# New queue orders on all engines of a gated delta-rule kernel, and the residual's product kept in PSUM

**Profiler page.** One profiled execution on the slowest core, in us unless ns is written; L12 is line 12 of the kernel. 1 busy time (PEld: TensorE's weight loads), 2 busy tenths in 40 slices (PEclk: granted clock), 3 DMA queues, 4 the chain that ended last, 5 costly groups with the idle time before them and its releaser, 6 DMA issues. The chain is left out here.

```text
span 3381.2 us, 116979 instructions
## 1 busy us (share of the span) xinstructions
PE 3202.0 (95%) x51008; PEld 2181.8 (65%) x51008; DVE 2463.0 (73%) x5802; ACT 1749.5 (52%) x3306; POOL 1094.8 (32%) x904
## 2 busy tenths in 40 slices
PE   6799999999999999999999999999999999879998
PEld 3466666666666666666666666666666666645554
DVE  6677777777777777777777777777777777645554
ACT  5455555555555555555555555555555555433332
POOL 1443443333343443333343443333343343200000
PEclk8899999999999999999999999999999999989999
DMA  5233233222333222222332223222232223200000
GB/s 144 57 53 64 47 51 52 44 63 52 53 53 68 44 50 53 58 49 52 52 68 51 46 49 62 51 49 50 53 68 53 48 47 52 56 33 25 19 19 19
DMA packets 757483, 175.67 MB, mean 52 GB/s; under 512 B 707568, under 2 KB 728432, under 8 KB 755824
## 3 DMA queue, kind: packets, MB, share of 16 engines
q1 hardware_dynamic: 756976, 168.19, 26.2%
HBM read 120.13 MB, written 39.58 MB: 47 GB/s over the span
## 5 line engine op out<-in xcount | busy, mean ns | idle before, releaser
L1257 PE MATMUL bank<-xT,w_sb 128*128 128x512 f32 x2048 | 1018.7, 621 | 9.9 <-PEq L506 5.2
L741 POOL TENSOR_TENSOR kq<-kq,product 128x510 f32<-128x510 f32 (+2 forms) x384 | 445.0, 1165 | 882.8 <-ACT kq L829 597.2
L1257 PEld LDWEIGHTS bank<-xT,w_sb 128*128 128x128 f32 x2048 | 349.5, 190 | 295.5 <-issue 251.7
L1042 DVE SCALAR_TENSOR_TENSOR kq<-bank,cw,kq 128x510 f32<-128x510 f32 (+2 forms) x384 | 286.7, 747 | 163.0 <-ACT kq L829 149.3
L729 POOL TENSOR_TENSOR dec_a<-gcrow,gcb 128x1024 f32<-128x1024 f32 x64 | 121.8, 1903 | 832.2 <-DMA gcb<-gcb_d 832.2
L1042 DVE SCALAR_TENSOR_TENSOR v_c<-bank,cw,v_c 128x510 f32<-128x510 f32 (+2 forms) x384 | 285.3, 743 | 9.0
L1060 DVE TENSOR_TENSOR x_un<-x_un,prod_un 128x15 f32<-128x15 f32 (+7 forms) x960 | 258.3, 269 | 32.9
L1056 DVE TENSOR_TENSOR prod_un<-a_un,x_un 128x15 f32<-128x15 f32 (+7 forms) x960 | 255.8, 266 | 30.1 <-DMA a_un<-a_d 3.2
L1285 PE MATMUL bank<-kq 64*64 64x128 f32 x4096 | 270.3, 271 | 4.4 <-DVE v_c L1042 2.1
L1389 PE MATMUL bank<-wo,u_sq 128*128 128x256 f32 x1024 | 260.9, 399 | 3.5 <-DVE u_sq L1125 3.5
L835 ACT ACTIVATE product<-bank,cw 128x512 f32<-128x512 f32 x384 | 246.7, 703 | 0.0
(11 more groups left out here) (170 smaller groups left out, 6004.7 us busy)
## 6 DMA issues: line engine op xcount, KB each, us to landing
xT<-xT_d SPq DMA_DIRECT2D x64, 512.0 KB, 3.8
gcrow<-gcrow_d SPq DMA_DIRECT2D x128, 256.0 KB, 4.5
a_d<-a_mat SPq DMA_DIRECT2D x256, 64.0 KB, 2.1
z_t<-z_d SPq DMA_DIRECT2D x256, 64.0 KB, 2.5
w_sb<-in_w_qkvz SPq DMA_DIRECT2D x8, 1024.0 KB, 5.9
x_un<-eye_un SPq DMA_DIRECT2D x64, 128.0 KB, 3.7
a_un<-a_d SPq DMA_DIRECT2D x64, 128.0 KB, 4.7
z_d<-t_un SPq DMA_DIRECT2D x64, 128.0 KB, 3.0
```

The lines of the kernel that those rows point to most:

```text
L741: nc.gpsimd.tensor_tensor(t[:, :, d:SEQ], t[:, :, d:SEQ], prod[:, :, 0:SEQ - d], ALU.add).then_inc(tap_added[i], 1)
L1042: ins = nc.vector.scalar_tensor_tensor(t[:, :, d:SEQ], src[:, :, 0:SEQ - d], cw_two[m.grp % 2][:, w:w + 1], t[:, :, d:SEQ], ALU.mult, ALU.add)
L1257: ins = nc.tensor.matmul(bank[:, :], w_two[m.grp % 2][:, h, s * P:(s + 1) * P], xT[m.par][:, h, :], start=(h == 0), stop=(h == HT - 1))
```

**Starting point.**

| | before |
|---|---|
| time, median of 3 runs (lowest to highest) | 3383.96 us (3382.12 to 3391.8) |
| profiled execution: time, span | 3383.12 us, 3381.2 us |
| granted TensorE clock, mean share of full speed | 0.988 |
| busy in the span: TensorE matmul / VectorE / ScalarE / GpSimd | 3202.0 / 2463.0 / 1749.5 / 1094.8 us |
| TensorE matmul busy between 1000 and 2600 us | 1556.50 of 1600 us, at clock 1.00 |

**Task.**

```python
qkvz = hidden @ w_qkvz.T              # 32 heads, q, k, v, z of 64 each
mixed = causal_depthwise_conv(concat(q, k, v), conv_w)      # 4 taps
g = -exp(A_log) * softplus(a + dt_bias);  beta = sigmoid(b)
q = l2norm(q) * 64 ** -0.5;  k = l2norm(k)
def step(S, (q, k, v, g, beta)):      # over 256 tokens
    S = S * exp(g)
    delta = (v - k @ S) * beta
    S = S + outer(k, delta)
    return S, q @ S
o = o * rsqrt(mean(o * o) + EPS) * norm_w * sigmoid(z)
x = x + layernorm(o @ w_out.T)        # then the feed-forward layer
```

**Modification.** All five queues get a new order; tasks move between turns with their stage index, and the semaphores follow. The substitution, which had six parts of two or three columns, is cut into 15 single columns; its first 13 now stand in the turn in which the unit blocks arrive, and the last two at the head of the next. The residual writes its product back into the PSUM bank in which the operand lies. The set of matmuls is the same. The diff, cut to its core (GpSimd, ScalarE and SyncE are reordered in the same manner):

```diff
                     def residual(m, c):
-                        own.need(own.mark(nc.vector.tensor_tensor(
-                            rhs[:, :, :], banks[4][:, 0:256].rearrange("p (a j) -> p a j", j=C),
-                            col(b_eg[m.par][:, c:G:NCH]).broadcast_to(four), ALU.mult)))
-                        nc.vector.tensor_tensor(rhs[:, :, :], grp(v_r[m.par], c), rhs[:, :, :], ALU.subtract).then_inc(rhs_done[c], 1)
+                        ks = banks[4][:, 0:256].rearrange("p (a j) -> p a j", j=C)
+                        own.need(own.mark(nc.vector.tensor_tensor(ks, ks, col(b_eg[m.par][:, c:G:NCH]).broadcast_to(four), ALU.mult)))
+                        nc.vector.tensor_tensor(rhs[:, :, :], grp(v_r[m.par], c), ks, ALU.subtract).then_inc(rhs_done[c], 1)
 # VectorE, turn
+                            substitute(s[2], 13, range(13, 14))
+                            substitute(s[2], 14, range(14, 15))
+                            decay_state(s[3], 2)
                             residual(s[3], 2)
-                            decay_state(s[3], 2)
+                            conv(s[1], 1, banks[0])
...
+                            sum_k(s[1], 1)
+                            scale_v(s[2], 0, banks[1])
+                            columns(s[1])
+                            add_squares(s[3], 0)
+                            scale_k(s[1], 1, banks[3])
                             scale_k(s[1], 0, banks[2])
+                            matrices(s[1], 1, banks[0])
...
+                            new_state(s[2], 0)
+                            accumulate(s[3], 0, banks[0])
+                            substitute(s[1], 0, range(0, 1))
...
+                            substitute(s[1], 3, range(3, 4))
                             residual(s[2], 1)
...
+                            new_state(s[2], 1)
+                            substitute(s[1], 10, range(10, 11))
+                            substitute(s[1], 11, range(11, 12))
+                            substitute(s[1], 12, range(12, 13))
 # TensorE, turn
-                            project(s[1], 6, banks[0])
-                            output(s[3], 0)
-                            solve(s[3], 1)
+                            project(s[1], 1, banks[0])
                             advance(s[3], 1)
+                            project(s[1], 3, banks[1])
                             output(s[3], 1)
                             key_state(s[3], 2)
+                            project(s[1], 0, banks[2])
                             solve(s[3], 2)
+                            v_tokens(s[2], 1, banks[3])
                             advance(s[3], 2)
+                            project(s[1], 4, banks[0])
                             key_state(s[3], 3)
+                            v_tokens(s[2], 0, banks[1])
                             output(s[3], 2)
...
                             key_state(s[2], 1)
+                            project_out(s[3], 1, banks[2])
+                            project(s[1], 7, banks[3])
+                            solve(s[2], 1)
 # SyncE, turn
-                            wait_for(sp, mats_done[0], s[3], 1)
-                            units_out(s[3])
                             load_gates(s[2])
+                            wait_for(sp, mats_done[3], s[3], 1)
+                            units_out(s[3])
                             units_in(s[3])
```

More of the change, by code:

```diff
@@ L570, in gated_delta_sandwich @@
             deca_done = sem2("deca_done")
+            decay_done = sem2("decay_done")
+            decp_done = sem2("decp_done")
             delta_done = {i: sem2(f"delta_done{i}") for i in (0, 1, 2, 3,)}
@@ L578, in gated_delta_sandwich @@
             ksq_done = {i: sem2(f"ksq_done{i}") for i in (0, 1,)}
-            kt_done = {i: sem2(f"kt_done{i}") for i in (0, 1,)}
+            kt_done = {i: sem2(f"kt_done{i}") for i in (0,)}
             ktok_full = {i: sem2(f"ktok_full{i}") for i in (0, 1,)}
-            mats_done = {i: sem2(f"mats_done{i}") for i in (0, 1,)}
+            mats_done = {i: sem2(f"mats_done{i}") for i in (0, 1, 2, 3,)}
             o_full = {i: sem2(f"o_full{i}") for i in (3,)}
-            og_done = {i: sem2(f"og_done{i}") for i in (0,)}
+            og_done = {i: sem2(f"og_done{i}") for i in (1,)}
             op_full = {i: sem2(f"op_full{i}") for i in (0, 1,)}
@@ L590, in gated_delta_sandwich @@
             qg_done = {i: sem2(f"qg_done{i}") for i in (1,)}
+            qsq_done = sem2("qsq_done")
             rhs_done = {i: sem2(f"rhs_done{i}") for i in (1, 2, 3,)}
             rk_done = sem2("rk_done")
-            score_full = {i: sem2(f"score_full{i}") for i in (0, 1, 2,)}
-            sdec_done = {i: sem2(f"sdec_done{i}") for i in (2,)}
+            score_full = {i: sem2(f"score_full{i}") for i in (0, 1, 3,)}
+            sdec_done = {i: sem2(f"sdec_done{i}") for i in (1,)}
             sq_added = {i: sem2(f"sq_added{i}") for i in (0, 1,)}
@@ L598, in gated_delta_sandwich @@
             state_done = {i: sem2(f"state_done{i}") for i in (0, 1, 2,)}
-            sub_done = {i: sem2(f"sub_done{i}") for i in (0, 1, 2, 3, 4, 5,)}
-            sumk_done = {i: sem2(f"sumk_done{i}") for i in (0,)}
+            sub_done = {i: sem2(f"sub_done{i}") for i in (14,)}
+            sumk_done = {i: sem2(f"sumk_done{i}") for i in (1,)}
             tap_added = {i: sem2(f"tap_added{i}") for i in (0, 1, 2, 3, 4, 5,)}
             tap_done = {i: sem2(f"tap_done{i}") for i in (0, 1, 2, 4, 5,)}
-            tap_prod = {i: sem2(f"tap_prod{i}") for i in (3, 4, 5,)}
+            tap_prod = {i: sem2(f"tap_prod{i}") for i in (1, 3, 4,)}
             usq_done = {i: sem2(f"usq_done{i}") for i in (0, 1,)}
@@ L613, in gated_delta_sandwich @@
             z16_full = sem2("z16_full")
-            z_clamped = {i: sem2(f"z_clamped{i}") for i in (1,)}
+            z_clamped = {i: sem2(f"z_clamped{i}") for i in (0, 1,)}
             z_d_out = sem2("z_d_out")
@@ L617, in gated_delta_sandwich @@
             z_in = sem2("z_in")
+            z_log = {i: sem2(f"z_log{i}") for i in (0,)}
             zoff_done = sem2("zoff_done")
@@ L707, in turn @@
                             x_out(s[3])
+                        if s[1]:
+                            load_x(s[1])
+                        if s[3]:
                             wait_for(sp, z_d_out, s[3], 16)
@@ L777, in turn @@
                             wait_for(pool, tap_added[4], s[3], 1)
-                            wait_for(pool, tap_prod[5], s[3], 1)
                             add_tap(s[3], 1, 3)
-                            add_tap(s[3], 0, 3)
-                            clamp(s[3], 0)
[L782 to L787, removed]
+                            wait_for(pool, decay_done, s[3], 1)
+                            mask(s[3])
+                            end_decays(s[3])
+                            wait_for(pool, o_full[3], s[3], 1, back=2)
+                            scale_q(s[3], 0)
+                            wait_for(pool, cols_done, s[3], 1)
+                            wait_for(pool, decp_done, s[3], 1)
+                            scale_decays(s[3])
+                            scale_q(s[3], 1)
+                        if s[2]:
+                            wait_for(pool, deca_done, s[2], 1, back=1)
+                            wait_for(pool, gc_in, s[2], 48)
+                            wait_for(pool, mats_done[3], s[2], 1, back=1)
+                            differences(s[2])
+                        if s[3]:
+                            clamp(s[3], 0)
+                        if s[2]:
+                            wait_for(pool, tap_done[2], s[2], 1)
+                            add_tap(s[2], 0, 1)
+                            wait_for(pool, tap_added[0], s[2], 1)
+                            wait_for(pool, tap_prod[1], s[2], 1)
+                            add_tap(s[2], 0, 2)
+                        if s[3]:
+                            wait_for(pool, z_exp[1], s[3], 1)
                             clamp(s[3], 1)
-                            scale_q(s[3], 1)
                     pipeline(pool, turn)
@@ L899, in log_var @@
                     def log_var(m, a, bank):
-                        if m.off == STEPS - 1 and a == 1:
+                        if m.off == STEPS - 1 and a == 0:
                             first_turned()
@@ L953, in turn @@
                         if s[1]:
[L954 to L958, removed]
-                            wait_for(act, tap_added[1], s[1], 1)
[L960 to L967, removed]
+                            tap_product(s[1], 1, 1, banks[1])
+                            wait_for(act, proj_full[0], s[1], 1)
+                            first_tap(s[1], 0, banks[2])
+                            wait_for(act, tap_added[1], s[1], 1)
+                            tap_product(s[1], 1, 3, banks[1])
+                            tap_product(s[1], 1, 2, banks[1])
+                            wait_for(act, proj_full[4], s[1], 1)
```

(156 more changed lines are left out.)

205 lines of the change are left out of this document (69 added, 136 removed).

**After the run.** Change in run time: -2.8%.

| | before | after |
|---|---|---|
| time, median (lowest to highest) | 3387.41 us (3382.12 to 3391.8, 4 runs) | 3293.64 us (3280.0 to 3298.95, 4 runs) |
| ratio of the times, 95% interval | | 0.9718 (0.9681 to 0.9754) |
| profiled execution: time, span | 3383.12, 3381.2 us | 3280.0, 3278.2 us |
| TensorE matmul busy, 1000 to 2600 us | 1556.50 us | 1587.02 us, at clock 1.00 |
| shortest period of a step on TensorE | 44.38 us | 42.68 us |

A period is read from the first solve of one step (`v_r,z_t`) to that of the next. The shortest leaves out the first and last periods, in which the pipeline fills and drains; the mean of all 63 is the distance of the first and the last of the 64 divided by 63: (2970.66 - 159.53) / 63 before, (2871.51 - 150.26) / 63 after.

The account below looks back on a forecast made before the run. TensorE was taken to bound the long middle stage; 3384.0 us less 72.6 us of residual wait gave 3311, plus 13 us for new waits made 3324 us, 8 times in 10 between 3306 and 3368.

Parts of the forecast that it names:

- TensorE bounds the middle, and its one wait comes from VectorE's order.: Long middle stage: TensorE, period 44.39 us, stands still once, 1.03 us, before chunk 2's solve, as VectorE runs nine columns first.
- the sum: Whole-kernel forecast: 3384.0 - 72.6 = 3311 us, plus 64 x 0.2 = 13 us for narrowly covered waits, gives 3324 us.
- Both the shorter substitution and the projection placed in front of the solve cover the wait.: Five columns left between new state and residual, and a 1.98 us projection between key-state product and solve, each cover the wait.
- The PSUM write is worth nothing.: The residual's PSUM write replaces one read and one write of a tile; at 0.42 us an operation, given no gain.
- The matmuls stay the same, so the floor is 3311 us.: TensorE over the whole span: unchanged matmuls without the residual wait need 3384.0 - 72.6 = 3311 us, about 43.3 us a step.
- 0.2 us a step is allowed for new waits, 13 us.: Narrowly covered waits, such as the scaled-key chain and the unit blocks' store and reload: 64 x 0.2 = 13 us allowed.
- The 72.6 us in the sum: TensorE's wait for the residual, summed over the whole span, which the prediction subtracted from 3384.0 us.

**Why the prediction had the direction and missed the size.**

The main cause of the 2.8% is that the end of VectorE's column substitution no longer holds TensorE. This stop cost 1.23 of the 1.70 us by which the steady period of a step became shorter. Freeing it in the old kernel by two moves (on VectorE the residual ahead of the last four columns, on ScalarE the copy that turns the units behind the first taps and delta's copy) took the time from 3384 to 3341 us, with 0.28 us a step of a stop still left in it. The second cause is that the same matmuls stand in a cheaper order in TensorE's queue, 0.46 us a step; a shorter fill of the pipeline gave 7.7 us.

- *TensorE bounds the middle, and its one wait comes from VectorE's order.* The bound was right: TensorE's busy time in the stretch of 1600 us rose from 1556.50 to 1587.02 us. The account of the wait was incomplete. The prediction saw one wait of 1.03 us a step, for the residual behind the substitution. With the residual alone moved ahead in the old kernel the time was 3396 us, no faster: a second way from the last column, through ScalarE's turning copy, the first taps and the convolution to the key tokens, took over (0.83 us) with a shorter one through delta's copy (0.28 us). The change frees both, because it ends the substitution earlier; so the sum was not hurt.
- *Both the shorter substitution and the projection placed in front of the solve cover the wait.* The wait went: no wait of TensorE for VectorE is left between 1000 and 2600 us. Which of the two would have been enough was not tried. Two of the 15 columns stood in the turn before already in the old order.
- *The PSUM write is worth nothing.* Right: with the product in a tile again the changed kernel took 3288 us, the same within the intervals.
- *The matmuls stay the same, so the floor is 3311 us.* This is the step that failed. The same matmuls in another order do not take the same time, and the measured 3294 us lie 17 us below that floor. Per step the shortest period fell by 44.38 - 42.68 = 1.70 us, not 1.03: about 0.2 us because the stop costs 1.23 us from start to start where its row says 1.02, and the other 0.46 us with three fewer changes of tile shape (25 instead of 28 changes a step between 128x128, 64x64, 64x48 and 32x32). That order has a price was shown by adding six changes to the changed kernel (two projections split in halves, an output moved): plus 1.03 us a step, 3339 us. Three changes at that price are 0.5 us. That just these three explain the 0.46 us was not isolated, but a second pair of kernels agrees: with both waits freed in the old order the period is 43.46 us, with 0.28 us of stopping still in it, and so ends 0.5 us above the new order too.
- *0.2 us a step is allowed for new waits, 13 us.* Between 180 and 2800 us no new wait for another engine came. What came is of another kind: the mean period lies 0.51 us above the shortest (before 0.24), with stops inside groups of small matmuls to which the trace gives no releaser (20.1 us in all between 180 and 2800 us, before 7.9). This took back 0.27 us a step, 17 us; that it comes close to the 13 us allowed is luck. The order of the matmuls and the missing restart behind the stop gave 0.66 us a step that the sum did not have.
- The fill of the pipeline was not in the sum; it gave 7.7 us. The 72.6 us in the sum also hold waits for the residual in the last steps, up to 4.4 us each; 3.8 us of such waits are still there in the kernel after.

In the profiled executions the terms are 63 x 1.03 = 65 us for the wait, 63 x 0.2 = 13 for restarting, 63 x 0.46 = 29 for the order of the matmuls, less 63 x 0.27 = 17 for the irregular steps, plus 7.7 for the fill: 98 us. The other 5 us of the 103 lie behind the last first solve and ahead of the steps, where the kernel with the new order and only the residual's product back in a tile shows no gain.

Why VectorE was late at all has a part that the prediction did not see. Behind the new state, two operations of the columns took 1.16 and 1.12 us, others of their kind about 0.22 us, and both lie in a stretch in which GpSimd works on the convolution (kernel before; GpSimd's row first, then VectorE's):

```profile
888.69 2.49 POOL L741 TENSOR_TENSOR kq<-kq,product 128x510 f32<-128x510 f32 x2 [10.00 <-ACT kq L829]
888.93 1.16 DVE L1060 TENSOR_TENSOR x_un<-x_un,prod_un 128x55 f32<-128x55 f32 x1
890.12 1.12 DVE L1056 TENSOR_TENSOR prod_un<-a_un,x_un 128x48 f32<-128x48 f32 x1
```

These some 1.8 us are more than the 1.03 us of TensorE's wait. Whether moving GpSimd's operations alone would have freed TensorE was not tried.

The Trainium skill, page "TensorEngine Tiling (Array Packing)", section "Tiling Modes", says under its key properties that a change of the tiling mode, other than a change of the tile, drains TensorE. The traces fit this: a projection takes 1.81 us behind other 128x128 matmuls and 1.91 us behind 64x64 ones, and each change that was added cost 0.17 us; a draining itself is in no row.

**What to carry to other kernels.**

When an engine is busy all the time, its work is not yet a floor: look at start-to-start distances of the same group in different neighbourhoods, count the changes of matmul tile shape, and put matmuls of one shape next to each other. When a wait is named, follow the late operation to everybody who waits for it; moving only the named consumer brought nothing here, since a second path from the same operation held TensorE for as long. A wait on a full engine can cost more than its row says: here 1.23 us where the row says 1.02.

**What the runs showed of the hardware that was not expected.**

- A change between 128x128 and 64x64 matmuls cost 0.17 us on average where six were added to a step, both in the group before it and in the group after it.
- The same second half of the residual, 128x256 with both inputs in SBUF, took 498 ns on average in the old order, 761 ns with the residual moved ahead alone, and 425 ns in the new order with the product in a tile. The averages are mixtures: in the old order between 180 and 2800 us 116 took about 425 ns, and the 59 that took over 600 ns all overlap an operation of GpSimd; the same holds for the 116 column operations that took over 600 ns there. That GpSimd holds VectorE in these is what the coincidence suggests; no run separated it.
- The irregular steps: in the kernel after, periods reach 46.58 us where the shortest is 42.68. They hold stops inside groups of small matmuls, up to 2.3 us, with no releaser. Each of the 30 such stops between 180 and 2800 us ends 2.3 to 3.0 us after a packet of 16 KB began on the DMA queue that the page calls `instruction`, and so do the 18 in the kernel before (2.2 to 3.0 us). Of moments taken at random about one in eight would lie so. For the longest stop the packet began at 996.22 us:

```profile
998.99 0.33 PE L1294 MATMUL bank<-masks,kq 64*64 64x64 f32 x4 [2.34 <-issue]
```

The stops are from 0.16 to 2.34 us long, yet end at much the same distance from their packet. That speaks for TensorE waiting there for instructions to be loaded; no run changed it, so this cause is argued and not shown.
